# Attention of a vision tower: a fourth PSUM bank for the maxima, softmax totals added up in SBUF, output copied by ScalarE, 13 bursts per half

**Trace summary.** One profiled execution on the slowest core, in us unless ns is written; L12 is line 12 of the kernel. 1 busy time (PEld: TensorE's weight loads), 2 busy tenths in 40 slices (PEclk: granted clock), 3 DMA queues, 4 the chain that ended last, 5 costly groups with the idle time before them and its releaser, 6 DMA issues. The chain is left out here.

```text
span 5902.4 us, 120473 instructions
## 1 busy us (share of the span) xinstructions
PE 5708.1 (97%) x37250; PEld 3357.9 (57%) x37250; DVE 4305.9 (73%) x8512; ACT 3292.9 (56%) x6852; POOL 4550.3 (77%) x1503
## 2 busy tenths in 40 slices
PE   7999998999999999999999999999999999985998
PEld 6777776555555555555555555555555555533566
DVE  5777776877777777777777777778777777726640
ACT  3555554366666666666666566666666666654332
POOL 2444444599999999999999899999999999983343
PEclk9999999799999999999999999999999999997999
DMA  3332335111011111101111110111111001006532
GB/s 89 101 101 96 97 104 154 38 35 33 21 36 33 30 27 41 40 20 41 37 31 29 41 40 20 41 37 31 29 40 39 20 20 29 17 16 178 128 87 45
DMA packets 197569, 308.54 MB, mean 52 GB/s; under 512 B 38038, under 2 KB 162334, under 8 KB 193998
## 3 DMA queue, kind: packets, MB, share of 16 engines
q1 hardware_dynamic: 184160, 282.80, 17.4%
q0 software_dynamic: 12432, 19.38, 1.7%
q10 hardware_dynamic: 478, 0.07, 0.0%
HBM read 178.45 MB, written 124.50 MB: 51 GB/s over the span
## 5 line engine op out<-in xcount | busy, mean ns | idle before, releaser
L1412 DVE TENSOR_REDUCE tops<-ps_m 128x1 f32<-128x448 f32 x5600 | 3080.4, 614 | 855.1 <-PE ps_m L1311 841.6
L1388 ACT ACTIVATE prob<-ps_s 128x448 f32<-128x448 f32 (+1 forms) x5600 | 2569.1, 558 | 1662.9 <-PE ps_s L1247 1333.9
L1217 POOL TENSOR_TENSOR tile_sum<-tile_sum,prob 128x1792 f32<-128x1792 f32 x560 | 2257.1, 4031 | 45.2
L1311 PE MATMUL ps_m<-keys,queries 96*128 96x448 f32 x5600 | 2155.7, 403 | 15.4 <-POOL ident_r L1195 9.2
L1247 PE MATMUL ps_s<-queries,keys 97*128 97x448 f32 (+1 forms) x5600 | 2072.8, 384 | 4.0 <-ACT prob L1388 3.9
L1217 POOL TENSOR_TENSOR tile_sum<-prob 128x1792 f32<-128x1792 f32 x392 | 1581.3, 4034 | 225.9 <-ACT prob L1388 220.9
L1311 PEld LDWEIGHTS ps_m<-keys,queries 96*128 96x128 f32 x5600 | 1035.7, 189 | 938.6 <-DVE tops L1412 618.8
L1263 PE MATMUL ps_o<-prob,values 128*32 128x448 f32 x11200 | 1244.2, 545 | 0.0
L1247 PEld LDWEIGHTS ps_s<-queries,keys 97*128 97x128 f32 (+1 forms) x5600 | 1045.2, 187 | 314.3 <-ACT prob L1388 137.2
L1263 PEld LDWEIGHTS ps_o<-prob,values 128*32 128x32 f32 x11200 | 296.2, 109 | 543.2 <-issue 370.5
L1275 PE MATMUL ps_d<-tile_sum,ones 128*32 128x448 f32 x3136 | 375.4, 550 | 7.8 <-POOL tile_sum L1217 7.8
(11 more groups left out here) (185 smaller groups left out, 4057.3 us busy)
## 6 DMA issues: line engine op xcount, KB each, us to landing
queries<-q_parts SPq DMA_DIRECT2D x288, 192.0 KB, 3.9
keys<-k_parts SPq DMA_DIRECT2D x96, 392.0 KB, 7.5
xT<-in_x SPq DMA_DIRECT2D x56, 224.0 KB, 2.5
hidden_and_bias<-base SPq DMA_DIRECT2D x28, 448.0 KB, 3.1
q_parts<-hi SPq DMA_DIRECT2D x56, 224.0 KB, 2.0
q_parts<-lo SPq DMA_DIRECT2D x56, 224.0 KB, 1.9
k_parts<-hi SPq DMA_DIRECT2D x56, 224.0 KB, 1.9
k_parts<-lo SPq DMA_DIRECT2D x56, 224.0 KB, 1.9
```

The source lines that it names most:

```text
L1217: nc.gpsimd.tensor_tensor(tile_sum[sum_of(x, k)][:, :, :], left, prob[:, t % SLOTS, :, :], ALU.add).then_inc(summed, 1)
L1311: mm = nc.tensor.matmul(o[:, 0:CH], tile[0:STACK, j, at:at + rows], keys[u][0:STACK, j, c * CH:(c + 1) * CH], start=True, stop=not corner, ...
L1388: nc.scalar.activation(prob[0:k, t % SLOTS, j, :], ps_s[0:k, score_bank(x.hm, i), 0:CH], ACT.Exp).then_inc(exp_done, 1)
L1412: nc.vector.tensor_reduce(tops[0:rows, j, r - blocks[0], c:c + 1], ps_m[0:rows, e % MB, 0:CH], AX.X, ALU.max).then_inc(m_used, 1)
```

**Old kernel.**

| | us |
|---|---|
| time, median of 3 runs (lowest, highest) | 5909.05 (5908.26, 5910.45) |
| profiled execution, its own time | 5904.21 |
| span of that execution in the profile | 5902.4 |
| busy in the stretch 1100 to 5305 us (4205 us): TensorE matmul | 4173.30 |
| the same: GpSimd | 3893.99 |
| the same: VectorE | 3238.07 |
| the same: ScalarE | 2595.49 |

**Task.**

```python
Bw, Nw, Cd = x.shape                                   # 4, 3136, 256
q, k, v = (qkv[:, :, 0], qkv[:, :, 1], qkv[:, :, 2])   # 8 heads of 32
attn = jnp.einsum('bnhd,bmhd->bhnm', q * scale, k)
rel_idx = coords[:, None] - coords[None, :] + (Nw - 1)
bias = jnp.transpose(rpb_table[rel_idx], (2, 0, 1))
attn = jax.nn.softmax(attn + bias[None], axis=-1)
out = jnp.einsum('bhnm,bmhd->bnhd', attn, v).reshape(Bw, Nw, Cd)
```

**Change tried.** The bank that `ps_d` held goes to `ps_m`, which has four banks instead of three. Each of the 8 totals of a half is now a matmul group of its own into the next bank of that ring, numbered together with the maxima; VectorE copies the first one into `den` in SBUF and adds the other seven to it, and `den` has two buffers. ScalarE, which copied `ps_d` to `den`, now copies `ps_o` to `out`, which VectorE did; `out` has one buffer instead of two. The bursts go from 18 to 13 per half and stand about 8 scores apart, the turns are issued 6 entries after their maxima instead of 3, and the eight pieces of the reciprocal come earlier in the half. The weighs, totals, scores and maxima are as many as before.

```diff
-TURN_AFTER = 3
+TURN_AFTER = 6
-BURSTS = [(0, 2, 1), (8, 9, 1), (16, 16, 2), (21, 21, 5), (29, 28, 1), (37, 35, 3), (45, 42, 1),
-          (50, 47, 4), (61, 57, 1), (69, 64, 1), (70, 67, 1), (75, 72, 1), (80, 77, 1), (82, 80, 3),
-          (90, 88, 1), (98, 95, 1), (99, 98, 3), (100, 101, 2)]
+BURSTS = [(7, 7, 2), (15, 15, 2), (23, 23, 4), (32, 32, 4), (40, 40, 1), (48, 48, 3), (56, 56, 2),
+          (64, 64, 3), (72, 72, 1), (80, 80, 3), (89, 89, 2), (94, 95, 3), (100, 102, 3)]
-KEEP_OUT_AT = 14
-RECIPS_AT = (47, 47, 76, 95, 95, 98, 98, 98)
+RECIPS_AT = (22, 30, 38, 46, 54, 62, 70, 78)
...
-        den = sb("den3", [128, CH])
-        out = [sb(f"out{i}", [128, CH]) for i in range(2)]
+        den = [sb(f"den3{i}", [128, CH]) for i in range(2)]
+        out = sb("out3", [128, CH])
-        MB = 3
+        MB = 4
-        ps_d = ps("ps_d", [128, 512])
...
+        groups = [(HG * (t + 1) + 3, WEIGH, t) for t in range(KT)]
+        groups.append((HG * 4 + 1, TOTAL, 0))
+        groups += [(HG * tiles[-1] + 14, TOTAL, k + 1) for k, tiles in enumerate(SUM_TILES)]
+        groups = [group[1:] for group in sorted(groups, key=lambda group: group[0])]
+        lagging = groups[len(groups) - LAG:]
...
+        def steps_of(x):
+            slot, at, issued, done = slot_of(x), 0, 0, 0
+            for until, maxes_by, n in BURSTS + [(TILES, MAXES_HALF, 0)]:
+                left, behind = until - at, maxes_by - done
+                for r in range(left):
+                    upto = maxes_by - behind + (2 * behind * (r + 1) + left) // (2 * left)
+                    yield from [(MAX, e) for e in slot[done:upto]]
+                    done = upto
+                    yield SCORE, at + r
+                yield from [(MAX, e) for e in slot[done:maxes_by]]
+                at, done = until, maxes_by
+                for g in range(issued, issued + n):
+                    what, k = (lagging + groups)[g]
+                    if g >= LAG or x.has_before:
+                        yield what, (k, g < LAG)
+                issued += n
+        def ring_of(x):
+            return [(what, k) for what, k in steps_of(x) if what in (MAX, TOTAL)]
...
             def normalize(h, v):
+                pool.wait_ge(o_kept, ONE + h + 1)
                 pool.wait_ge(recip_done, ONE + RECIPS * (h + 1))
-                nc.gpsimd.tensor_tensor(out[v][:, :], out[v][:, :], den[:, :], ALU.mult).then_inc(out_ready, 1)
+                nc.gpsimd.tensor_tensor(out[:, :], out[:, :], den[v][:, :], ALU.mult).then_inc(out_ready, 1)
...
-            def total(x, k):
-                if k == 0:
-                    pe.wait_ge(den_kept, ONE + x.h)
-                else:
+            def total(x, k, number, bank):
+                pe.wait_ge(m_used, ONE + number - MB + 1)
+                if k > 0:
                     pe.wait_ge(summed, ONE + x.h * ADDS_HALF + sum(ADDS[:k]))
                 for j in range(HG):
                     moving = prob[:, 0, j, :] if k == 0 else tile_sum[sum_of(x, k - 1)][:, j, :]
-                    mm = nc.tensor.matmul(ps_d[j * DH:(j + 1) * DH, 0:CH], ones[:, int(k > 0), :], moving,
-                                          start=(k == 0), stop=(k == SUMS))
-                mm.then_inc(d_used, 1)
+                    mm = nc.tensor.matmul(ps_m[j * DH:(j + 1) * DH, bank, 0:CH], ones[:, int(k > 0), :], moving,
+                                          start=True, stop=True)
+                mm.then_inc(m_ready, 1)
...
-            def keep_den(h):
-                act.wait_ge(d_used, ONE + D_ITEMS * (h + 1))
-                act.wait_ge(out_ready, ONE + h)
-                nc.scalar.activation(den[:, :], ps_d[:, 0:CH], ACT.Copy).then_inc(den_kept, 1)
+            def keep_out(h):
+                act.wait_ge(tile_used, ONE + BEHIND + KT * (h + 1))
+                act.wait_ge(out_out, ONE + 16 * h)
+                nc.scalar.activation(out[:, :], ps_o[:, 0:CH], ACT.Copy).then_inc(o_kept, 1)
...
-                    if t == 3 and x.has_before:
-                        keep_den(x.h - 1)
+                    if t == KEEP_OUT_AFTER and x.has_before:
+                        keep_out(x.h - 1)
...
+            def add_total(x, k, number, bank):
+                dve.wait_ge(m_ready, ONE + number + 1)
+                if k == 0:
+                    if not (isinstance(x.h, int) and x.h < 2):
+                        dve.wait_ge(out_ready, ONE + x.h - 1)
+                    nc.vector.tensor_copy(den[x.v][:, :], ps_m[:, bank, 0:CH]).then_inc(m_used, 1)
+                    return
+                dve.wait_ge(m_used, ONE + number_of_total(x, k - 1) + 1)
+                nc.vector.tensor_tensor(den[x.v][:, :], ps_m[:, bank, 0:CH], den[x.v][:, :], ALU.add).then_inc(m_used, 1)
```

More of the change, by code:

```diff
@@ L909, in _ @@
             rounds(act, one, after_first)
+SCORE, MAX, WEIGH, TOTAL = "score", "max", "weigh", "total"
 PHASES = B * G
@@ L987, in full_attention @@
         ps_o = ps("ps_o", [128, 512])
-        ps_d = ps("ps_d", [128, 512])
-        s_ready, exp_done, tile_used, d_used, summed = (
-            sem("s_ready3"), sem("exp_done"), sem("tile_used"), sem("d_used"), sem("summed"))
+        s_ready, exp_done, tile_used, summed = sem("s_ready3"), sem("exp_done"), sem("tile_used"), sem("summed")
         m_ready, m_used, shift_ready = sem("m_ready"), sem("m_used"), sem("shift_ready")
@@ L998, in full_attention @@
         shift_in = [sem(f"shift_in{p}") for p in range(2)]
-        o_kept, den_kept, recip_done, out_ready = sem("o_kept3"), sem("den_kept"), sem("recip_done"), sem("out_ready")
-        out_out = [sem(f"out_out{u}") for u in range(2)]
+        o_kept, recip_done, out_ready, out_out = sem("o_kept3"), sem("recip_done"), sem("out_ready"), sem("out_out")
         HALVES = PER_IMAGE * PHASES
@@ L1003, in full_attention @@
         SUMS = len(SUM_TILES)
-        D_ITEMS = SUMS + 1
         BEHIND = SLOTS - 1
@@ L1007, in full_attention @@
         NORMALIZE_AT = 21
+        KEEP_OUT_AFTER = 2
         ROUND = G * PER_IMAGE
         entries, slots = max_entries()
-        ENTRIES = len(entries)
         MAXES_HALF = len(slots[0])
-        assert ENTRIES % MB == 0
         ADDS = [len(tiles) - 1 for tiles in SUM_TILES]
@@ L1049, in after @@
             n.h = x.h + 1
+            n.has_next = not (isinstance(n.h, int) and n.h == HALVES - 1)
             wraps = x.s == PER_IMAGE - 1
@@ L1084, in added @@
                 n += adds
+        groups = [(HG * (t + 1) + 3, WEIGH, t) for t in range(KT)]
[3 more added lines that the diff above has]
+        lagging = groups[len(groups) - LAG:]
+        late_totals = [k for what, k in lagging if what == TOTAL]
+        RING_HALF = MAXES_HALF + SUMS + 1
+        PROLOGUE = slots[0][-1][0] + 1
@@ new lines, in full_attention, with slot_of @@
+        assert ROUND * RING_HALF % MB == 0
+        def slot_of(x):
+            y = after(x)
+            return [(e, n) for e, n in slots[y.s] if not (n and last_phase(y))] if x.has_next else []
+        def steps_of(x):
[14 more added lines that the diff above has]
+                issued += n
+            assert issued == len(groups)
@@ new lines, in ring_of, with ring_base, ring_place @@
+        def ring_of(x):
+            return [(what, k) for what, k in steps_of(x) if what in (MAX, TOTAL)]
+        def ring_base(x):
+            if last_phase(x) and x.h == HALVES - 1:
+                return ring_base(half_before(x)) + len(ring_of(half_before(x)))
+            if not x.has_before:
+                return PROLOGUE
+            return PROLOGUE - len(late_totals) + RING_HALF * x.h
+        def ring_place(x):
+            return 0 if not x.has_before else (PROLOGUE - len(late_totals) + RING_HALF * x.hm) % MB
@@ new lines, in half_before, with number_of_total @@
+        def half_before(x):
+            y = Half(FIRST_ROUND, (x.hm - 1) % ROUND)
+            y.h = x.h - 1
+            y.b = x.b - int(x.hm == 0)
+            y.has_before = not (isinstance(y.h, int) and y.h == 0)
+            return y
+        def number_of_total(x, k):
+            if k in late_totals:
+                if not x.has_next:
+                    return ring_base(x) + len(ring_of(x)) + late_totals.index(k)
+                y = after(x)
+                return ring_base(y) + ring_of(y).index((TOTAL, (k, True)))
+            return ring_base(x) + ring_of(x).index((TOTAL, (k, False)))
@@ L1120, in load_corner, with shifts @@
                 sp.dma_start(corner_lo[:, :, :].bitcast(F32), d.corner[x.g, :, 1]).then_inc(corner_in, 16)
-            def shifts(x, p):
-                sp.wait_ge(m_used, ONE + ENTRIES * x.p + entry_of_turn(x.s, p) + 1)
+            def shifts(x, p, at):
+                sp.wait_ge(m_used, ONE + at + 1)
                 for j in range(2):
@@ L1130, in store @@
                 sp.wait_ge(out_ready, ONE + x.h + 1)
-                sp.dma_start(d.a2[G * PER_IMAGE * x.b + G * x.s + x.g], out[x.v][:, :]).then_inc(out_out[x.v], 16)
```

(145 more changed lines are left out.)

**Predicted.** TensorE was taken to bound the attention stage, GpSimd close behind. Gains of 1.4 and 0.9 us per half, kept as 2.1 us, times 56 gave 118 us less: 5792 us, range 5735 to 5870 us.

**Outcome.** Change in run time: -2.6%.

The changed kernel took 5755.32 us (median; 5752.18 to 5758.93), against 5908.82 us before in the same comparison: 153.5 us less, a ratio of 0.974 with a 95% interval of 0.9723 to 0.9757. The profiled execution took 5755.45 us with a span of 5753.5 us.

A forecast was written before the change was run, and what follows sets the result against it.

The forecast's parts named there:

- a burst loses some 0.34 us beyond its work: TensorE, attention stage: each burst costs 0.34 us beyond its groups; five fewer counted as 1.4 us saved per half.
- the discount from 1.7 us: Bursts on TensorE: five fewer save 1.7 us per half, counted as 1.4 us because some old neighbours are barely apart.
- A fourth bank and even runs: TensorE waiting for VectorE at the maxima: about half of 1.8 us lost per half goes away, 0.9 us.
- VectorE gets some 4 us more: VectorE per half: eight reads of totals less one copy add 4 us; busy 58 of 74.9 us, it has room.
- The strongest way to the other side: Totals in the in-order ring make TensorE wait for VectorE: half 76 us, 5970 us in all; chance of slower 0.12.
- GpSimd limits the gain: GpSimd's adds and multiplication make 69.7 us per half, with store and next shift rows behind; halves of 72.8 us expected.
- The prediction's two gains: TensorE per half: 1.4 us from five fewer bursts and 0.9 us less waiting through a fourth bank and even runs.
- the 0.2 us taken off: Half length: gains of 1.4 and 0.9 us were named, but only 2.1 us less per half was forecast.

**Why the prediction was right in direction and wrong in its terms.**

The main cause of the 153.5 us gain: fewer bursts and a fourth entry of the ring together. The ring is the banks that maxima and totals go through, and an entry more lets TensorE run one further maximum or total ahead of VectorE. Either alone brought little or nothing against the kernel before, because the rest of the change costs time by itself: with 18 bursts and TensorE held to three entries, the changed kernel was 149 us slower than the kernel before. From there the fourth entry alone gave 169 us, the 13 bursts alone 54 us, and both 306 us. So the changed kernel with 18 bursts took 5892.29 us, only 20 us (0.3%) less than the kernel before beside it, and thirteen bursts on top of it brought 137 us more. Thirteen bursts put alone into the kernel before made it 188 us slower.

Losses below are the time between TensorE's starts beyond its usual steps; a run is the stretch of scores and maxima between two bursts.

- *TensorE bounds the half, 74.9 us long, and a burst loses some 0.34 us beyond its work; five fewer save 1.4 us per half*: right in mechanism, low in size. In the traces the loss at bursts fell from 6.06 to 4.30 us per half, 1.76 us, which is 0.35 us for each of the five; the discount from 1.7 us, for bursts of before that are barely apart, did not come about. A burst turns TensorE from 128-column weights to four 32-column tiles and back: the first group starts 0.30 us after the last score where the usual step is 0.21 us. The Trainium skill, in "TensorEngine Tiling (Array Packing)", Key Properties, says that a change of the tiling mode drains TensorE; the longer steps into and out of a burst agree with that, though no run here shows the drain by itself.
- *A fourth bank and even runs take 0.9 us of the 1.8 us of waiting*: here the prediction failed, in the size of the bank's term. As a net change it came near, since the loss in runs and at turns fell by 1.0 us, or by 1.6 us without the new wait for the shift rows; but that was luck, as 0.9 us is the small difference of two large effects. The prediction weighed the bank against the short runs of before. With 13 bursts a run has about eight maxima, and VectorE takes 0.53 us for each where TensorE can make one every 0.41 us. With three entries the timeline shows five maxima before TensorE falls to VectorE's pace; by estimate one entry more is worth 0.53 / (0.53 - 0.41), or about four, further maxima, and covers the run. Thirteen bursts alone in the kernel before raised the loss in runs by 4.45 us per half. Holding the changed kernel to three entries cost 253 us, 4.5 us per half, and the loss in runs went from 1.14 to 5.57 us.
- *VectorE gets some 4 us more and has room for it*: wrong as a claim about TensorE's time. VectorE was busy 78% of the time from 2000 to 4000 us before, but the totals come in order between the maxima and each holds a bank until it is added. With 18 bursts and three entries, the totals' new path and ScalarE's copy of the output alone made the kernel 103 us slower, 1.8 us per half; the fourth entry more than makes up for it. The sign of the rest of the change hangs on the schedule: with 13 bursts and three entries, the kernel with all the rest of the change took 6008 us and the kernel before 6096 us.
- *The strongest way to the other side: the ring makes TensorE wait and a half takes 76 us*: this mechanism is real and was named with about the right price. The changed kernel held to three entries shows it, with a half of 76.6 us; with the fourth entry it does not come about.
- *GpSimd limits the gain, and the store and the shift rows stand behind its multiplication; halves of 72.8 us*: the chain does bind. The changed kernel waits for the shift rows at the start of many halves, and issuing them ahead of the store gave 43 us, 0.8 us per half. But it did not keep the half at 72.8 us: it came to 72.1 us, and with the order turned to 71.3 us, with GpSimd's adds unchanged. What cost time was the store in the queue behind GpSimd's multiplication, rather than GpSimd's 69.7 us of work.

The prediction's two gains make 2.3 us per half, of which it kept 2.1 us without a row for the 0.2 us taken off; 2.8 us were measured, and 5755 us instead of 5792 us. The misses all go the same way and add up: 0.36 us more from the bursts, 0.14 us more from the waits, and the 0.2 us.

Some causes stay open. The earlier reciprocals and the later turns cost 46 us with 18 bursts and three entries; the places of the loss point to the reciprocals, but the two were not tried apart, nor undone in the changed kernel. Which part of the rest of the change gives 88 us with 13 bursts and three entries was not tried apart either. And of the 43 us that the order of store and shift rows is worth, the trace shows 27.6 us as waiting for the shift rows.

**What to carry to other kernels.**

Before merging bursts on TensorE, count how far its ring reaches: if the consumer needs 0.53 us for what the producer makes in 0.41 us, each further buffer carries about four items (an estimate from 0.53 / 0.12), and a run longer than the ring covers goes on at the consumer's pace, though the consumer is idle for a quarter of the time on average, as VectorE was with 13 bursts alone (busy 1492 of 2000 us). A buffer and a schedule that each look small or even harmful alone can be worth much together, so price a bank at the run length that the new schedule will have, not at the old one. And when the main engine gets faster, look for what stands in a queue behind a late operation of another engine: here a store ahead of two small transfers cost 43 us.

**What the runs showed of the hardware.**

TensorE's busy share told almost nothing of these differences. In the stretch 2000 to 4000 us of the kernel before with 13 bursts, and then of the changed kernel (length, busy us, granted clock, DMA share, GB/s):

```profile
2000.00:4000.00 2000.00, 1959.37 (x11919) 1.00 0.13 32
```

```profile
2000.00:4000.00 2000.00, 1977.67 (x12931) 1.00 0.14 35
```

Both are busy for 98% or 99% of it at the same granted clock, and yet one issues 8% fewer matmuls (11919 against 12931) in the same time. The Trainium skill, in "Perfetto Trace Analysis", Identifying the Most-Contended Engine, says that the matmul busy share is not a good measure of how close a kernel is to its limit, because pipelined matmuls look smaller in a trace; these two lines agree.

A reduction of VectorE has a mean of 0.61 us in the page, but seven in a row took 3.81 us: successive ones overlap, and the pace that TensorE meets is 0.53 us. Part of what a late VectorE costs TensorE is a longer step after the late maximum: in the kernel before with 13 bursts the score behind such a maximum starts 0.31 us after it (3010.97 to 3011.28), where 0.21 us is the usual step.
